# Second attention of an eight-batch transformer block: inverting the row sums on GpSimd instead of VectorE

## The chip, the cores and the metric

The kernel runs on one core of one Trainium2 chip. The metric is the device time of one launch in microseconds (us). The core's engines work through their own instruction streams in order and meet only at semaphores: TensorE (PE in the profile, with its weight loads as PEld), VectorE (DVE), ScalarE (ACT), GpSimd (POOL) and SyncE (SP, which only issues DMA transfers here; POOL issues some too).

## The reference, cut to what matters

For each of 8 batches of 256 rows by 256 columns the block computes

```
h  = attention_A(x)          # 16 heads of 16, softmax, sigmoid gate per head and row, renormalised,
                             # mixed with a field term, output projection
y  = attention_B(h)          # 16 heads of 16, causal mask, softmax, output projection
x1 = x + y
out = x1 + spectral_ffn(x1)  # linear: folded into one 256 x 256 matrix and a bias
```

Both softmaxes divide by a sum over the keys. The change concerns attention B's:

```
scores = einsum('bqhd,bkhd->bhqk', q, k) * d ** -0.5
scores = where(mask, -inf, scores)
attn   = softmax(scores)              # exp(s - max) / row sum
ctx    = einsum('bhqk,bkhd->bqhd', attn, v)
```

The kernel sums exp(s - max) times v and exp(s - max) times ones in the same matmul and multiplies the first by the inverse of the second afterwards.

## The kernel before, in words

**Tiles and steps.** A batch has two tiles of 128 channels (KT = 2). The program is a software pipeline over steps s = -1 to 10, written out by hand in the same order on every engine. Step s has a first half of up to 16 units (SCORE_A: attention A's scores of batch s + 1 for the row maxima, and its transposed scores of batch s for the exponentials) and a second half of up to 12 units (SCORE_B: attention B's scores of batch s - 1 for the maxima, transposed scores of batch s - 2). A unit k is two or four small matmuls into one bank on each side. Step 6 has no projection of a new batch any more, step 7 no attention A maxima, step 8 no first half, and steps 8 to 10 run out the last batches.

**A unit on the engines.** TensorE writes `score` (line 956 for A, 969 and 972 for B) and `scoreT` (986 for A, 1004 for B). VectorE takes the row maxima of `score` (`maxima`, line 669); there are two `score` banks, so the scores of unit k wait for the maxima of unit k - 2. ScalarE takes the exponential of `scoreT` into `prob` (`exps`, line 430), also with two banks. For B, GpSimd then zeroes the later keys (`hide_later_keys`, line 310), and TensorE weighs the values (`weigh`, line 1024). `turn_max` (line 923) and `store_max` (lines 661, 663) bring the maxima into a row that is sent by DMA into Q.

**Normalising B.** For each batch b and tile k: ScalarE copies the even heads' sums out of PSUM (`take_even`, line 438), then `normalise_b` on VectorE works in pieces: piece 0 adds the odd heads (`row_sums`, two operations, line 686), piece 1 swaps halves so that each channel sees its row sum (shuffle, line 690, into `den`), piece 2 inverts it (reciprocal, line 722), piece 3 multiplies (line 726, into `oB`). Each piece adds to the semaphore `norm["B"]`, ten per batch. `leave_out` on TensorE (line 938) multiplies `oB` by the output weights, VectorE adds the residual (line 733), and GpSimd stores the result (`store`, line 353).

**Splitting Q and K of B.** The projections are kept as sums of three bf16 parts, and this runs over three engines in order: ScalarE takes the high part (`split_high`, 416), GpSimd the remainder (`remainders`, 319, tile `rB`), ScalarE the middle part (`split_mid`, 425), GpSimd the low part (`lows`, 328). SyncE's queue sends the high and middle parts, then GpSimd's queue sends the low ones (`stack_low`); TensorE waits for all of them before the second half of the step. On ScalarE `split_mid` of B stands among the exponentials of units 0 and 2 of the first half.

Of the kernel before, what the change touches and what calls it, by code (L numbers as in the profile page):

```python
# [9 lines left out]
ALU = mybir.AluOpType  # L10
# [3 lines left out]
P = 128  # L14
NB, S, E = 8, 256, 256
# [16 lines left out]
NORM = {"A": 14, "B": 10}  # L32
# [37 lines left out]
def there(batch):  # L70

    return 0 <= batch < NB
# [7 lines left out]
def program(nc, d, out):  # L80
    with ExitStack() as ctx:
        def sb(name, shape, dt=F32):
            return ctx.enter_context(nc.sbuf_tensor(name, shape, dt))

        def sem(name):
            return ctx.enter_context(nc.semaphore(name))
# [43 lines left out]
        B = attention("B", 1, 2, stacks_b)  # L130
# [16 lines left out]
        qsq = sb("qsq", [P, 16])  # L147
        qn = sb("qn", [P, 4])
        half = sb("half", [P, 1])
        lcoef = sb("lcoef", [P, 8])  # L150
        rcoef = sb("rcoef", [P, 8])
        bsum = sb("bsum", [P, E])
# [59 lines left out]
        norm = {"A": sem("normA"), "B": sem("normB")}  # L212
# [74 lines left out]
        @block.gpsimd  # L287
        def _(pool):
            for b in range(2):
                pool.dma_start(x[:, b], d["xT"][b]).then_inc(x_in[b], 16)  # L290
            pool.memset(half[:], -0.5).then_inc(consts, 1)
            pool.memset(ones[:], 1.0).then_inc(consts, 1)

            def causal_masks():
                pool.memset(mask[:], 0.0).then_inc(consts, 1)
                pool.wait_ge(consts, 3)

                pool.affine_select(out=mask[:], in_=mask[:], compare_op=ALU.is_ge, fill=MASKED, base=0,
                                   pattern=[[0, 4], [-1, P]], channel_multiplier=1).then_inc(consts, 1)


            def hide_later_keys(b, k):

                pool.wait_ge(t_exp["B"], SCORE_B * b + k + 1)
                tile, i = k // 6, k % 6
                if i < 4:
                    block = prob[0][:, i * 2 * S:(i + 1) * 2 * S].rearrange("p (h s) -> p h s", s=S)[:, :, 0:P]
                else:
                    block = prob[1][:, (i - 4) * 4 * P:(i - 3) * 4 * P].rearrange("p (h s) -> p h s", s=P)
                pool.affine_select(out=block, in_=block, compare_op=ALU.is_ge, fill=0.0, base=0,  # L310
                                   pattern=[[0, 2 if i < 4 else 4], [1, P]], channel_multiplier=-1).then_inc(seen, 1)

            def remainders(n, b):

                att = ATT[n]
                part = att["part"][b % len(att["part"])]
                for c, i in enumerate((1, 0)):
                    pool.wait_ge(high[n], 2 * b + c + 1)
                    pool.tensor_tensor(att["r"][:, i, :], att["f"][:, i, :], part[:, i, 0, :],  # L319
                                       ALU.subtract).then_inc(rest[n], 1)  # L320

            def lows(n, b):

                att = ATT[n]
                part = att["part"][b % len(att["part"])]
                for c, i in enumerate((1, 0)):
                    pool.wait_ge(mid[n], 2 * b + c + 1)
                    pool.tensor_tensor(part[:, i, 2, :], att["r"][:, i, :], part[:, i, 1, :],
                                       ALU.subtract).then_inc(low[n], 1)

            def stack_low(n, b):

                att = ATT[n]
                pool.wait_ge(low[n], 2 * (b + 1))
                at_least(pool, t_mm[n], SCORES[n] * (b - 1))
                pool.tensor_tensor(tick[:], half[0:1, :], half[0:1, :], ALU.add)
                for part, slot, name in STACK:
                    if part == 2:
                        pool.dma_start(att[name][b % 2][slot * HD:(slot + 1) * HD, :, :],
                                       att["part"][b % len(att["part"])][:, "QK".index(name), part, :]  # L340
                                       ).then_inc(low_in[n][b % 2], 16)

            def residual(b):

                pool.wait_ge(xo_in, 16 * (b + 1))
                for k in range(KT):
                    last_add = pool.tensor_tensor(xres[:, k, :], xres[:, k, :], bias_bc[:], ALU.add)
                last_add.then_inc(res_sb, 1)

            def store(b):  # L350

                pool.wait_ge(out_sb, b + 1)
                pool.dma_start(out[b], ybuf[:]).then_inc(y_out, 16)

            pool.wait_ge(consts, 2)
            remainders("A", 0)
            lows("A", 0)
            stack_low("A", 0)
            for b in range(2, NB):
                pool.dma_start(x[:, b], d["xT"][b]).then_inc(x_in[b], 16)  # L360
            causal_masks()
            pool.wait_ge(dve_set, 5)
            pool.tensor_tensor(fst[:, 4:5], fst[:, 3:4], half[0:NB, :], ALU.pow).then_inc(pool_set, 1)
            remainders("A", 1)
            lows("A", 1)
            for s in STEPS:
                if there(s - 1):
                    remainders("B", s - 1)
                    lows("B", s - 1)
                    stack_low("B", s - 1)  # L370
                if s >= 0 and there(s + 2):
                    remainders("A", s + 2)
                    lows("A", s + 2)
                if there(s - 3):
                    if s == 3:
                        pool.wait_ge(cp_set, 20)
                    residual(s - 3)
                    store(s - 3)
                if there(s - 2):
                    pool.dma_start(xres[:], d["xo"][s - 2]).then_inc(xo_in, 16)  # L380
                if there(s + 2):
                    stack_low("A", s + 2)
                if there(s - 2):
                    for k in range(SCORE_B):
                        hide_later_keys(s - 2, k)
                if s == -1:
                    pool.wait_ge(dve_set, 13)
                    pool.tensor_tensor(qn[:, 2:3], qn[:, 0:1], half[:], ALU.pow).then_inc(pool_set, 1)
                    pool.tensor_tensor(qn[:, 3:4], qn[:, 1:2], half[:], ALU.pow).then_inc(pool_set, 1)
            pool.wait_ge(y_out, 16 * NB)  # L390
# [152 lines left out]
        def _(dve):  # L543
# [170 lines left out]
            def normalise_b(b, k, piece):  # L714

                cols, at = slice(k * S, (k + 1) * S), NORM["B"] * b + NORM["B"] // 2 * k
                num, tmp, den = B["pv"][:, 0, cols], B["pv"][:, 1, cols], B["den"][:, cols]
                if piece < 2:
                    row_sums("B", b, k, piece)
                if piece == 2:  # L720
                    dve.wait_ge(norm["B"], at + 3)
                    dve.reciprocal(tmp, den).then_inc(norm["B"], 1)  # L722
                if piece == 3:
                    dve.wait_ge(norm["B"], at + 4)
                    at_least(dve, out_mm, b)
                    dve.tensor_tensor(B["o"][:, k, :], num, tmp, ALU.mult).then_inc(norm["B"], 1)
# [12 lines left out]
            for s in STEPS:  # L739
                for k in range(SCORE_A):  # L740
                    if there(s + 1):
                        tile, pair = k // HT, k % HT
                        maxima("A", s + 1, k, slice(2 * pair, 2 * pair + 2), S, tile)
                    if s == -1:
                        field_k(k)
                    if k == 0 and s > 0 and there(s):
                        gate(s)
                    if k == 1 and there(s - 2):
                        store_max("B", s - 2)
                    if there(s - 3):  # L750
                        if k in (2, 3, 5):
                            normalise_b(s - 3, 1, {2: 0, 3: 1, 5: 3}[k])
                        if k == 3:
                            normalise_b(s - 3, 1, 2)
                        if k == 14:
                            leave_out(s - 3)
                    if there(s) and 11 <= k < 15:
                        normalise_a(s, 0, k - 11)
# [16 lines left out]
                for k in range(SCORE_B):  # L775
# [9 lines left out]
                    if k == 6 and there(s + 1):  # L785
                        store_v_a(s + 1)
                    if there(s - 2):
                        if k in (9, 10, 11):
                            normalise_b(s - 2, 0, k - 9)
                        if k == 11:  # L790
                            normalise_b(s - 2, 0, 3)
                if s == 0:
                    dve.wait_ge(mm_set, 16)
                    dve.tensor_scalar(Weff[:], scoreT[0][:], 1.0 / E, None, ALU.mult).then_inc(cp_set, 1)
# [515 lines left out]
```

## Time and profile before

| what | value |
|---|---|
| time, median of 3 runs | 481.92 us (476.22 to 482.62) |
| the profiled execution | 480.34 us |
| its span, first to last instruction | 478.6 us |
| granted TensorE clock, mean | 0.898 of full speed |
| busy: PE, DVE, ACT, POOL | 398.7, 319.6, 225.3, 170.7 us |
| chain that ended last: PE, DVE, SP's queue, DMA | 47%, 22%, 10%, 8% |
| the same chain, reciprocal of B (line 722) | 3.9% |

Between the span and the time of the same execution lie 1.7 us. The busy shares are means over the set-up (about the first 70 us), the full steps and the run-out, which have different limits; where an engine is late is read from the instructions of a step in order of time. In these a row gives the start, the busy time, the engine, the line, the operation, the tiles, how many instructions were merged, and in square brackets the engine's idle time before it with the instruction that ended it. Rows of merged instructions overlap a little. The seams between steps at which attention B is normalised lie near 192.7, 239.4, 286.5, 334.0, 376.2, 414.9, 444.6 and 462.7 us.

### The profile page before, as it was taken

The page shows a single profiled execution, that of the slowest core. Times are in us where ns is not written, and L with a number is a line of the kernel's source. Part 1 is how long each engine was busy: PE and PEld are TensorE (multiplying, and loading weights), DVE is VectorE, ACT ScalarE, POOL GpSimd, SP SyncE. Part 2 cuts the span into 40 slices and gives each one's busy share as a digit, 9 for nine tenths or more (in the row PEclk, how much of TensorE's full clock was granted, in tenths as well). Part 3 has the DMA queues.
Part 4 walks back from the last instruction along what each step waited for, and adds up shares of the span by engine and source line. Part 5 has one row for each costly group of instructions (what it writes and reads, how often), then busy time and mean ns, then how long its engine had stood idle before and what let it go on. Part 6 is the DMA issues. An engine that isn't in the chain of part 4 may idle for free.

```text
span 478.6 us, 7785 instructions
## 1 busy us (share of the span) xinstructions
PE 398.7 (83%) x2930; PEld 265.2 (55%) x2930; DVE 319.6 (67%) x581; ACT 225.3 (47%) x462; POOL 170.7 (36%) x259
## 2 busy tenths in 40 slices
PE   4897899798888989997998899889789968829671
PEld 3662476576455647665665666556557545616440
DVE  2048596924678678976797679767978855835742
ACT  1610017324814846763676367636644954605340
POOL 1732001212312343535363435343513623443350
PEclk9895589899979989997999799979899997977986
DMA  6996040833874984849183909390911471190010
GB/s 221 287 217 95 0 68 2 102 33 54 112 109 56 107 122 46 95 62 162 16 111 67 154 4 112 69 153 2 120 41 43 63 94 45 30 128 21 12 35 22
DMA packets 34814, 39.45 MB, mean 82 GB/s; under 512 B 7241, under 2 KB 30281, under 8 KB 34777
## 3 DMA queue, kind: packets, MB, share of 16 engines
q1 hardware_dynamic: 31320, 28.47, 40.2%
q0 software_dynamic: 3456, 10.49, 11.5%
q8 instruction: 23, 0.38, 0.4%
q14 instruction: 15, 0.11, 0.1%
HBM read 9.25 MB, written 2.10 MB: 24 GB/s over the span
## 4 chain that ended last, share of the span: by engine, by line
PE 47%; DVE 22%; SPq 10%; DMA 8%; issue 8%; ACT 3%; POOL 2%; DVEq 0%; ACTq 0%; POOLq 0%
PE side L814 8%; PE side L827 8%; PE weighed L1024 5%; SPq L240 5%; DVE nmaxA L669 5%; DMA QB<-partB 5%; PE scoreT L1004 4%; PE score L972 4%; DVE pvB L722 4%; PE score L956 4%; PE score L969 3%; SPq L230 3%; DMA QA<-partA 3%; PE side L938 3%; PE scoreT L986 2%
## 5 line engine op out<-in xcount | busy, mean ns | idle before, releaser
L430 ACT ACTIVATE prob<-scoreT 128x512 f32<-128x512 f32 x224 | 132.5, 602 | 173.0 <-PE scoreT L1004 97.6
L669 DVE TENSOR_REDUCE nmaxA<-score 128x2 f32<-128x512 f32 x128 | 85.4, 679 | 32.8 <-PE score L956 32.2
L669 DVE TENSOR_REDUCE nmaxB<-score 128x2 f32<-128x512 f32 (+1 forms) x96 | 65.2, 684 | 49.7 <-PE score L972 49.4
L310 POOL TENSOR_SCALAR_AFFINE_SELECT prob<-prob 128x256 f32<-128x256 f32 (+1 forms) x96 | 47.0, 495 | 95.6 <-ACT prob L430 95.2
L956 PE MATMUL score<-KA,QA 96*128 96x256 bf16 x256 | 52.9, 293 | 10.7 <-DVE nmaxA L669 7.7
L1004 PE MATMUL scoreT<-QB,KB 98*128 98x256 bf16 (+1 forms) x256 | 41.0, 267 | 15.1 <-DMA QB<-partB 12.6
L986 PE MATMUL scoreT<-QA,KA 98*128 98x256 bf16 x256 | 49.4, 276 | 4.2 <-ACT prob L430 3.6
L969 PE MATMUL score<-mask,identb 128*128 128x256 bf16 (+1 forms) x96 | 33.8, 353 | 9.8 <-DVE nmaxA L669 5.7
L972 PE MATMUL score<-KB,QB 96*128 96x128 bf16 (+1 forms) x256 | 40.5, 267 | 0.0
L319 POOL TENSOR_TENSOR rA<-fA,partA 128x512 f32<-128x512 f32 x16 | 18.4, 1155 | 60.7 <-ACT partA L416 60.7
L1004 PEld LDWEIGHTS scoreT<-QB,KB 98*128 98x128 bf16 x256 | 21.2, 104 | 33.9 <-DMA QB<-partB 13.5
L986 PEld LDWEIGHTS scoreT<-QA,KA 98*128 98x128 bf16 x256 | 22.0, 99 | 28.2 <-issue 10.4
L1024 PE MATMUL weighed<-prob,VA 128*32 128x256 f32 x512 | 36.9, 408 | 0.1
L956 PEld LDWEIGHTS score<-KA,QA 96*128 96x128 bf16 x256 | 23.0, 100 | 25.3 <-DVE nmaxA L669 15.4
L827 PE MATMUL side<-x,w_wqk 128*128 128x256 f32 x128 | 34.5, 404 | 0.4 <-DMA w_wqk<-wqk_in 0.4
L827 PE MATMUL side<-oA,w2qk 128*128 128x256 f32 x128 | 33.2, 385 | 0.3 <-DVE oA L711 0.3
L972 PEld LDWEIGHTS score<-KB,QB 96*128 96x128 bf16 x256 | 25.7, 111 | 9.6 <-issue 4.7
L1024 PE MATMUL weighed<-prob,VB 128*32 128x128 f32 (+1 forms) x512 | 28.3, 340 | 2.2 <-POOL prob L310 2.1
L319 POOL TENSOR_TENSOR rB<-fB,partB 128x512 f32<-128x512 f32 x16 | 18.5, 1169 | 31.2 <-ACT partB L416 31.2
L722 DVE RECIPROCAL pvB<-denB 128x256 f32<-128x256 f32 x16 | 28.0, 1749 | 0.3
L704 DVE RECIPROCAL denA<-pvA 128x256 f32<-128x256 f32 x16 | 27.9, 1742 | 0.1
L827 PEld LDWEIGHTS side<-x,w_wqk 128*128 128x128 f32 x128 | 23.9, 203 | 4.3 <-DVE shiftB L663 0.7
(169 smaller groups left out, 639.5 us busy)
## 6 DMA issues: line engine op xcount, KB each, us to landing
KA<-partA SPq DMA_DIRECT2D x40, 128.0 KB, 4.9
QA<-partA SPq DMA_DIRECT2D x40, 128.0 KB, 4.8
KB<-partB SPq DMA_DIRECT2D x40, 128.0 KB, 4.9
QB<-partB SPq DMA_DIRECT2D x40, 128.0 KB, 5.6
x<-xT_in POOLq DMA_DIRECT2D x8, 256.0 KB, 11.2
G<-Gh SPq DMA_DIRECT2D x16, 128.0 KB
xres<-xo_in POOLq DMA_DIRECT2D x8, 256.0 KB, 5.2
y_out_dram<-ybuf POOLq DMA_DIRECT2D x8, 256.0 KB, 3.6
```

The costliest lines, as they stand in the source:

```text
L310: pool.affine_select(out=block, in_=block, compare_op=ALU.is_ge, fill=0.0, base=0, pattern=[[0, 2 if i < 4 else 4], [1, P]], channel_multi ...
L430: act.activation(prob[unit % 2][:, at:at + 2 * S], scoreT[k % 2][:], ACT.Exp, scale=SCALE).then_inc(t_exp[n], 1)
L669: dve.tensor_reduce(to, score[k % 2][:].rearrange("p (h s) -> p h s", s=cols), AX.X, ALU.max, negate=True).then_inc(s_max[n], 1)
L722: dve.reciprocal(tmp, den).then_inc(norm["B"], 1)
L814: m = pe.matmul(ps, lhsT, rhs, start=i == 0, stop=i == len(terms) - 1)
L827: mm = pe.matmul(ps[:, m * S:(m + 1) * S], weights[:, k, i * E + m * P:i * E + (m + 1) * P], src[:, k, :], start=k == 0 and m == 0, stop=k ...
L956: mm = pe.matmul(score[k % 2][:, i * S:(i + 1) * S], A["Q"][b % 2][0:SHIFT, h, cut(tile)], A["K"][b % 2][0:SHIFT, h, :], start=True, stop= ...
L969: pe.matmul(ps[:].rearrange("p (h s) -> p h s", h=n)[:, :, cols - P:cols], identb[:], mask[:, 0:n, :], start=True, stop=False, skip_group_ ...
L972: mm = pe.matmul(ps[:, i * cols:(i + 1) * cols], B["Q"][b % 2][0:SHIFT, h, cut(tile)], B["K"][b % 2][0:SHIFT, h, 0:cols], start=False, sto ...
L986: mm = pe.matmul(scoreT[k % 2][:, i * S:(i + 1) * S], A["K"][b % 2][0:KDIM, h, cut(unit % KT)], A["Q"][b % 2][0:KDIM, h, :], start=True, s ...
L1004: mm = pe.matmul(ps[:, i * cols:(i + 1) * cols], B["K"][b % 2][0:KDIM, h, cut(keys)], B["Q"][b % 2][0:KDIM, h, S - cols:S], start=True, st ...
L1024: mm = pe.matmul(weighed[tile][32 * g:32 * g + 32, (i + 1) * S - cols:(i + 1) * S], v[b % len(v)][:, keys, tile * PAIRS + g, HD * i:HD * i ...
```

## The change

The reciprocal leaves VectorE. GpSimd computes `den` to the power of -1 instead, in a new function `invert`, with one 128 x 256 instruction per batch and tile. Tile 0 is inverted behind all twelve `hide_later_keys` of the batch, tile 1 in the next step between `remainders("B")` and `lows("B")`. VectorE's pieces 0 and 1 of tile 0 move from units 9 and 10 to units 8 and 9 of the second half; its multiplication moves from unit 11 to unit 1 of the next step's first half. The multiplication of tile 1 moves from unit 5 to unit 6.

```
+            pool.memset(minus[:], -1.0)
...
+            def invert(b, k):
+
+                cols = slice(k * S, (k + 1) * S)
+                pool.wait_ge(norm["B"], NORM["B"] * b + NORM["B"] // 2 * k + 3)
+                pool.tensor_tensor(B["pv"][:, 1, cols], B["den"][:, cols], minus[:].broadcast_to([P, S]), ALU.pow).then_inc(norm["B"], 1)
...
                 if there(s - 1):
                     remainders("B", s - 1)
+                if there(s - 3):
+                    invert(s - 3, 1)
+                if there(s - 1):
                     lows("B", s - 1)
                     stack_low("B", s - 1)
...
                     for k in range(SCORE_B):
                         hide_later_keys(s - 2, k)
+                    invert(s - 2, 0)
...
-                if piece == 2:
-                    dve.wait_ge(norm["B"], at + 3)
-                    dve.reciprocal(tmp, den).then_inc(norm["B"], 1)
...
                     if there(s - 3):
-                        if k in (2, 3, 5):
-                            normalise_b(s - 3, 1, {2: 0, 3: 1, 5: 3}[k])
-                        if k == 3:
-                            normalise_b(s - 3, 1, 2)
+                        if k == 1:
+                            normalise_b(s - 3, 0, 3)
+                        if k in (2, 3, 6):
+                            normalise_b(s - 3, 1, {2: 0, 3: 1, 6: 3}[k])
...
                     if there(s - 2):
-                        if k in (9, 10, 11):
-                            normalise_b(s - 2, 0, k - 9)
-                        if k == 11:
-                            normalise_b(s - 2, 0, 3)
+                        if k in (8, 9):
+                            normalise_b(s - 2, 0, k - 8)
```

GpSimd at the seam of steps 2 and 3, from the last hidden keys (tile `prob`) to the DMA of the low parts (`QB`, `KB`). Before:

```order
L310 AFFINE_SELECT prob<-prob 128x512 x2
L319 TENSOR_TENSOR rB<-fB,partB 128x512 x2
L328 TENSOR_TENSOR partB<-rB,partB 128x512 x2
L336 TENSOR_TENSOR tick<-half 1x1
L339 DMA QB<-partB 16x8x512
L339 DMA KB<-partB 16x8x512
```

And with the change:

```order
L312 AFFINE_SELECT prob<-prob 128x512 x2
L349 TENSOR_TENSOR pvB<-denB,minus 128x256
L321 TENSOR_TENSOR rB<-fB,partB 128x512 x2
L349 TENSOR_TENSOR pvB<-denB,minus 128x256
L330 TENSOR_TENSOR partB<-rB,partB 128x512 x2
L338 TENSOR_TENSOR tick<-half 1x1
L341 DMA QB<-partB 16x8x512
L341 DMA KB<-partB 16x8x512
```

One power operation (line 349) stands ahead of the remainders of B now, and one ahead of its low parts.

VectorE at the same seam, from the row sums of tile 0 to the store of the maxima (`shiftB`). Before:

```order
L686 SCALAR_TENSOR_TENSOR pvB<-weighed,parity,pvB 128x256 x2
L669 TENSOR_REDUCE nmaxB<-score 128x2
L690 STREAM_SHUFFLE denB<-pvB 128x256
L669 TENSOR_REDUCE nmaxB<-score 128x2
L722 RECIPROCAL pvB<-denB 128x256
L726 TENSOR_TENSOR oB<-pvB 128x256
L669 TENSOR_REDUCE nmaxA<-score 128x2
L676 TENSOR_SCALAR Gh<-ecoh 16x256
L669 TENSOR_REDUCE nmaxA<-score 128x2
L661 CAST shiftB<-side 32x128
L663 TENSOR_TENSOR shiftB<-side,shiftB 32x128
```

And with the change:

```order
L698 SCALAR_TENSOR_TENSOR pvB<-weighed,parity,pvB 128x256 x2
L681 TENSOR_REDUCE nmaxB<-score 128x2
L702 STREAM_SHUFFLE denB<-pvB 128x256
L681 TENSOR_REDUCE nmaxB<-score 128x2 x2
L681 TENSOR_REDUCE nmaxA<-score 128x2
L688 TENSOR_SCALAR Gh<-ecoh 16x256
L681 TENSOR_REDUCE nmaxA<-score 128x2
L673 CAST shiftB<-side 32x128
L675 TENSOR_TENSOR shiftB<-side,shiftB 32x128
L735 TENSOR_TENSOR oB<-pvB 128x256
```

The reciprocal is gone, the row sums and the shuffle come one maxima ahead of where they were, and the multiplication stands behind the store of the maxima.

VectorE just behind that, tile 1 of the same batch. Before:

```order
L686 SCALAR_TENSOR_TENSOR pvB<-weighed,parity,pvB 128x256 x2
L669 TENSOR_REDUCE nmaxA<-score 128x2
L690 STREAM_SHUFFLE denB<-pvB 128x256
L722 RECIPROCAL pvB<-denB 128x256
L669 TENSOR_REDUCE nmaxA<-score 128x2 x2
L726 TENSOR_TENSOR oB<-pvB 128x256
```

And with the change:

```order
L698 SCALAR_TENSOR_TENSOR pvB<-weighed,parity,pvB 128x256 x2
L681 TENSOR_REDUCE nmaxA<-score 128x2
L702 STREAM_SHUFFLE denB<-pvB 128x256
L681 TENSOR_REDUCE nmaxA<-score 128x2 x3
L735 TENSOR_TENSOR oB<-pvB 128x256
```

The reciprocal is gone here too, and one more maxima stands between the shuffle and the multiplication.

## Rows read from the trace of the kernel before

**Rows 1.** Stretches: length, busy time of each engine (instructions), granted clock, DMA share, GB/s.

```profile
286.50:298.00 11.50, 10.70 (x94) 7.15 (x87) 11.29 (x19) 8.35 (x19) 7.12 (x9) 1.00 0.90 111
343.90:347.40 3.50, 3.49 (x14) 2.62 (x15) 2.86 (x5) 1.19 (x2) 0.00 (x0) 0.53 0.65 119
```

**Rows 2.** Groups by line and shape: busy, mean ns of one, idle before.

```profile
L722 DVE RECIPROCAL pvB<-denB 128x256 f32<-128x256 f32 x16 | 28.0, 1749 | 0.3
L347 POOL TENSOR_TENSOR xres<-xres,bias_bc 128x256 f32<-128x256 f32 x16 | 11.7, 755 | 0.0
...
L336 POOL TENSOR_TENSOR tick<-half 1x1 f32<-1x1 f32 x16 | 3.0, 189 | 1.0
...
L363 POOL TENSOR_TENSOR fst<-fst,half 8x1 f32<-8x1 f32 x1 | 0.6, 568 | 7.5 <-DVE fst L580 7.5
L388 POOL TENSOR_TENSOR qn<-qn,half 128x1 f32<-128x1 f32 x1 | 0.6, 565 | 22.8 <-DVE lcoef L632 22.8
```

**Rows 3.** VectorE in order of time, seam of steps 4 and 5.

```profile
286.55 1.74 DVE L722 RECIPROCAL pvB<-denB 128x256 f32<-128x256 f32 x1
...
294.07 1.75 DVE L722 RECIPROCAL pvB<-denB 128x256 f32<-128x256 f32 x1
...
296.88 0.41 DVE L726 TENSOR_TENSOR oB<-pvB 128x256 f32<-128x256 f32 x1
```

**Rows 4.** TensorE in order of time, the same seam.

```profile
291.18 0.38 PE L986 MATMUL scoreT<-QA,KA 98*128 98x256 bf16 x2
...
296.43 0.39 PE L956 MATMUL score<-KA,QA 96*128 96x256 bf16 x2 [0.47 <-DVE nmaxA L669]
...
300.36 0.38 PE L956 MATMUL score<-KA,QA 96*128 96x256 bf16 x2
```

**Rows 5.** GpSimd and ScalarE in order of time, the same seam.

```profile
286.88 2.27 POOL L319 TENSOR_TENSOR rB<-fB,partB 128x512 f32<-128x512 f32 x2
...
288.11 0.61 ACT L425 ACTIVATE partB<-rB 128x512 bf16<-128x512 f32 x1
288.88 0.60 ACT L430 ACTIVATE prob<-scoreT 128x512 f32<-128x512 f32 x1 [0.15 <-PE scoreT L986]
```

**Rows 6.** TensorE in order of time, first half of step 6.

```profile
341.22 0.39 PE L956 MATMUL score<-KA,QA 96*128 96x256 bf16 x2 [0.77 <-DVE nmaxA L669]
...
343.91 0.61 PE L956 MATMUL score<-KA,QA 96*128 96x256 bf16 x2 [0.97 <-DVE nmaxA L669]
```

**Rows 7.** SyncE's queue in order of time, step 7.

```profile
379.88 0.60 SPq L240 DMA_DIRECT2D QB<-partB  x1
380.73 1.18 SPq L248 DMA_DIRECT2D QB<-shiftB  x2
```

**Rows 8.** Step 8: GpSimd, SyncE's queue, TensorE; then DMA by line, KB, us to landing.

```profile
415.58 2.50 POOL L319 TENSOR_TENSOR rB<-fB,partB 128x512 f32<-128x512 f32 x2
...
420.55 0.59 SPq L240 DMA_DIRECT2D QB<-partB  x1
...
431.27 0.61 PE L1004 MATMUL scoreT<-QB,KB 98*128 98x256 bf16 x2 [7.41 <-DMA QB<-partB]
...
KB<-partB POOLq DMA_DIRECT2D x8, 128.0 KB, 6.5
```

**Rows 9.** GpSimd and VectorE in order of time, seam of steps 8 and 9.

```profile
442.66 1.73 POOL L310 TENSOR_SCALAR_AFFINE_SELECT prob<-prob 128x256 f32<-128x256 f32 x3 [0.81 <-ACT prob L430]
...
450.42 0.43 DVE L726 TENSOR_TENSOR oB<-pvB 128x256 f32<-128x256 f32 x1
```

**Rows 10.** GpSimd and VectorE in order of time, seam of steps 9 and 10.

```profile
461.81 1.72 POOL L310 TENSOR_SCALAR_AFFINE_SELECT prob<-prob 128x256 f32<-128x256 f32 x3 [0.81 <-ACT prob L430]
...
465.18 0.88 DVE L686 SCALAR_TENSOR_TENSOR pvB<-weighed,parity,pvB 128x256 f32<-128x256 f32 x2
466.09 0.44 DVE L690 STREAM_SHUFFLE denB<-pvB 128x256 f32<-128x256 f32 x1
...
468.36 0.42 DVE L726 TENSOR_TENSOR oB<-pvB 128x256 f32<-128x256 f32 x1
```

More of the change, by code:

```diff
@@ L149, in program @@
         half = sb("half", [P, 1])
+        minus = sb("minus", [P, 1])
         lcoef = sb("lcoef", [P, 8])
```

## The prediction, made before the changed kernel was timed

> **What bounds the kernel now.** I read the stretches first, then each engine in order of time at the eight seams where attention B is normalised, because a mean over the run hides which engine is late where. At a full seam VectorE is busy for 11.29 of 11.5 us and TensorE for 10.70 of the same 11.5 [rows 1]. So VectorE is the later engine there, but TensorE has only 0.8 us to give. The two reciprocals take 1.74 and 1.75 us of VectorE's time [rows 3]. TensorE feels them once, 0.47 us, when the scores of unit 6 wait for a maxima [rows 4]. That is the first thing to see: 28.0 us of reciprocals [rows 2] stand on VectorE's path, and TensorE has its own work for nearly all of that time. Step 6 has no projection of a new batch to fill the time: TensorE waits 0.77 and 0.97 us for maxima [rows 6], and its granted clock then falls to 0.53 for 3.5 us, about the lower of its two levels (1.2 instead of 2.4 GHz) [rows 1]. In the run-out (steps 8 to 10) nothing overlaps any more: the multiplications at 450.42 and 468.36 us end chains that everything waits for [rows 9, 10].
>
> **The price of the power operation, P.** The trace has no 128 x 256 power. It has two small ones on GpSimd: 568 ns on 8 partitions and 565 ns on 128, each for one column, where an addition of one element takes 189 ns [rows 2]. As 8 and 128 partitions cost the same, partitions are worked on side by side and columns decide. An addition of 128 x 256 takes 755 ns [rows 2].
> - Lower end: the columns stream as an addition's do and the extra 0.565 - 0.189 = 0.38 us is paid once: P = 0.755 + 0.38 = 1.1 us.
> - Upper end: every column pays it, 256 x 0.38 = 96 us.
> - I take the nearest row of the same shape on the same engine, the addition, times the ratio of the two one-column rows: 0.755 x 0.565 / 0.189 = 2.3 us (2.26).
>
> The GPSIMD Engine Reference of the Trainium skill (section 7, Performance pitfalls for Q7 kernels) says that a dependent chain of fp32 operations advances one operation in 4 cycles, and its section 3.1 that a longer loop body runs at roughly 3 operations a cycle, at 1.2 GHz. If the whole extra 0.38 us were such a chain (451 cycles, 113 operations), a column would cost 38 cycles and P would be an estimated 8 us, with which the sum below would be about 83 us slower. No run here shows it yet; the rows allow it, since it lies between their ends.
>
> **The change part by part, against the profiled 480.34 us.**
>
> *Full seams (start of steps 3 to 5, three of a kind).* VectorE loses 3.5 us of reciprocals, of which TensorE can take back its 0.47 us wait. The new cost lies on GpSimd. The inversion of tile 0 goes ahead of the remainders `rB`, which now start at once behind the last hidden keys, at 286.88 us [rows 5]. Behind `rB` waits ScalarE's `split_mid` (0.61 us), and behind that in ScalarE's order the exponentials of unit 1 (0.60 us), which ran at 288.88 [rows 5] and which the transposed scores of unit 3 need, at 291.18 [rows 4]. The new time of these exponentials' end is 286.88 + P + 1.14 (half of 2.27) + 0.61 + 0.60 = 289.2 + P, so TensorE waits P - 2.0. For P = 2.3 that is 0.26, and the seam gains 0.47 - 0.26 = 0.2; three give **-0.6 us**. The multiplication of tile 0 stands behind the store of the maxima, later than 286.88 + P, and costs 0.41 us [rows 3] on an engine that has 3.5 us less to do. The inversion of tile 1 delays the low parts' DMA on GpSimd's queue by about P plus the wait for the shuffle, some 5 us; I cost that at nothing, as TensorE needs them only at the second half, over 10 us later; without that cover each step would pay up to those 5 us. The row sums a unit sooner I cost at nothing too, and they gain nothing: tile 0's inversion stands behind all twelve hidden-key operations on GpSimd anyway, so the earlier shuffle only waits longer.
>
> *Step 6.* The two waits of 0.77 and 0.97 us go [rows 6]: **-1.7 us**. The clock could give back up to 3.5 x (1 - 0.53) = 1.6 us more [rows 1]; I keep that as a bound, since the exponentials wait there too.
>
> *Step 7.* SyncE's queue starts the maxima's transfer at 380.73, and was free at 379.88 + 0.60 = 380.48 [rows 7]. VectorE's earlier store of the maxima gains only that: **-0.2 us**.
>
> *Step 8.* TensorE waits 7.41 us until 431.27 for the parts of the last batch [rows 8]. Two routes lead there. Through SyncE's queue the middle parts need `rB`, now at 415.58 + P + 2.50, and 0.6 of ScalarE, so 418.7 + P against 420.55 [rows 8]: P - 1.9 late. Through GpSimd's queue: `rB` ends at 418.1 + P, the inversion of tile 1 at 418.1 + 2P, two subtractions 2.3, about 0.8 for the issues, 6.5 to land [rows 8], so 427.7 + 2P, which is 2P - 3.5 late. With 2.26 this decides: **+1.0 us**.
>
> *Seam of steps 8 and 9.* From the last hidden keys at 442.66 + 1.73 = 444.39 [rows 9] the chain is now P, multiplication 0.43, row sums 0.88, shuffle 0.44, P, multiplication 0.43 [rows 9, 10]: it ends at 446.57 + 2P, before at 450.42 + 0.43 = 450.85. That is 2P - 4.3: **+0.2 us**. The row sums of tile 1 now stand in VectorE's order behind the multiplication of tile 0, which waits for GpSimd; so both inversions are paid in a row.
>
> *Seam of steps 9 and 10.* The same from 461.81 + 1.72 = 463.53: 465.71 + 2P against 468.36 + 0.42 = 468.78 [rows 10], 2P - 3.1: **+1.5 us**.
>
> The sum is -0.6 - 1.7 - 0.2 + 1.0 + 0.2 + 1.5 = +0.2 us, 480.5 us against the profiled 480.34. That execution lies 0.3% under the median of 481.92, so on the median's footing **482 us**: the time doesn't change. About 2% (9.6 us) is what a measurement of this kernel can tell from no change.
>
> **The rivals.**
>
> *Faster.* P at its lower end of 1.1: the full seams gain 1.4, step 6 its 1.7 and 1.6 of clock, step 7 0.2, step 8 nothing (SyncE's queue stays), the last seams 2.0 and 0.8, together -7.8: 474 us on the median's footing. What speaks for it is VectorE's 11.29 busy us of 11.5 [rows 1]; what speaks against more is TensorE's 10.70 in the same stretch. Even the cheapest power doesn't pass 2%; only something outside the sum could. Chance of over 2%: 0.08. The cheap cases below that are part of my forecast.
>
> *Slower: GpSimd pays for this what it pays for other elementwise work.* A two-operand 128 x 256 takes 755 ns on GpSimd [rows 2] and 0.41 us on VectorE [rows 3], a ratio of 1.84. Applied to the reciprocal's 1.749 [rows 2], P = 3.2. Then the full seams lose 0.7 each, 2.2; step 6 keeps 0.5 of its gain, as ScalarE's wait of 1.2 eats the rest; step 7 nothing; step 8 +2.9; the last seams +2.1 and +3.3. Sum +10: 492 us. The place is GpSimd's one stream, in which two inversions in a row stand ahead of what ScalarE, TensorE and the DMA wait for. The point from which it decides is P = 3.1, where the sum passes 9.6 us. From about P = 4.5 a longer chain rules the seams: both inversions and about 7 us of other links (`rB`, split, exponentials, even sums, row sums, maxima, shuffle, multiplication) lie between 286.88 and the scores of unit 9 at 300.36 [rows 4], so a seam pays 2P - 6.5. With P = 6 the five seams of steps 3 to 7 pay 27.5 less the 1.7, and the run-out 8.5, 7.7 and 8.9: +51, 533 us. Chance of P between 3.1 and 6: 0.25. The GPSIMD Engine Reference (section 4.1, Engine selection) advises VectorE for elementwise work as GpSimd is about 2 times slower with two inputs, 1.96 in its section 3.1; the ratio of 1.84 here agrees.
>
> *Much slower: columns overlap only in part.* Half-way between the ends on a scale of ratios, the root of 1.1 x 96 is P = 10: five seams at 13.5 less 1.7, and 16.5, 15.7 and 16.9, together +115: 597 us. Chance 0.13. The page named above gives 8 us, as worked out there, which would be this rival.
>
> *Each column alone.* P = 96: sixteen of them, hidden by some 45 us in all, make the kernel about 2,000 us. For it speaks that the one-column rows show no overlap; against it that the addition's one-column cost of 189 ns falls to 3 ns a column in a stream. Chance 0.06.
>
> **How the numbers follow.** The forecast (P from 1.1 to 3.1, within 2%) has 0.48, faster 0.08, the slower rivals 0.25 + 0.13 + 0.06 = 0.44. The range of 473 to 531 leaves out the two last rivals and the outermost of the first; my forecast's own range is 474 to 491. Faster by over 2%: 0.08, within 2%: 0.48, slower by over 2%: 0.44.
>
> **What would show each step.** The duration of `pvB<-denB,minus` on GpSimd decides most: 2 us fits, 3 us and more is the rival. At the full seams VectorE's busy time should fall from 11.29 to about 8 us and TensorE's 0.47 us wait for `nmaxA` should be gone; a new wait of TensorE for `prob`, behind ScalarE's `partB<-rB`, near unit 3 shows P - 2.0. Step 6 should lose its waits for `nmaxA`. In step 8 the wait for `QB` or `KB` should end about 1 us later against the other work, and the last of it should be a transfer of GpSimd's queue. In the run-out `pvB<-denB,minus` should stand twice in the chain that ended last at either seam. The prediction is wrong if P is far from 2.3, or if GpSimd's power slows VectorE's instructions beside it.

## The result, and the profile after

The changed kernel takes **1100.68 us** (median of 4 runs, 1100.24 to 1102.33) against 479.82 us before (4 runs), a ratio of **2.296 [2.277, 2.314]**. I forecast 482 us, no change, with a range up to 531: the forecast was wrong by 619 us. (Ratios with an interval compare undisturbed runs alone, those at the higher granted clock; medians are over all runs.)

The price of the power operation stands in the groups by line, where the multiplications behind it show the wait (busy, mean ns of one, idle before and what ended it):

```profile
L349 POOL TENSOR_TENSOR pvB<-denB,minus 128x256 f32<-128x256 f32 x16 | 658.2, 41137 | 17.3 <-DVE denB L702 17.3
L735 DVE TENSOR_TENSOR oB<-pvB 128x256 f32<-128x256 f32 x16 | 19.2, 1201 | 621.0 <-POOL pvB L349 621.0
```

One inversion takes 41.14 us, where I had put 2.3. Sixteen are 658.2 us of GpSimd's time; the reciprocals that they replace took 28.0 [rows 2]. The chain that ended last turns over accordingly; before, POOL had 2% of it. Its shares by engine:

```profile
POOL 63%; PE 23%; DVE 6%; issue 3%; ACT 2%; DMA 1%; SPq 1%; POOLq 0%; ACTq 0%; DVEq 0%
```

One seam shows how the time passes on. GpSimd in order of time, start of step 3:

```profile
194.69 41.16 POOL L349 TENSOR_TENSOR pvB<-denB,minus 128x256 f32<-128x256 f32 x1
235.83 2.44 POOL L321 TENSOR_TENSOR rB<-fB,partB 128x512 f32<-128x512 f32 x2
240.79 41.13 POOL L349 TENSOR_TENSOR pvB<-denB,minus 128x256 f32<-128x256 f32 x1 [2.52 <-DVE denB L702]
281.90 2.44 POOL L330 TENSOR_TENSOR partB<-rB,partB 128x512 bf16<-128x512 f32 x2
```

ScalarE, TensorE and VectorE in the same stretch:

```profile
237.00 0.63 ACT L437 ACTIVATE partB<-rB 128x512 bf16<-128x512 f32 x1 [40.98 <-POOL rB L321]
237.54 0.58 ACT L442 ACTIVATE prob<-scoreT 128x512 f32<-128x512 f32 x1
238.02 0.83 ACT L450 ACTIVATE pvB<-weighed,parity 128x256 f32<-128x256 f32 x2
...
238.18 0.61 PE L993 MATMUL scoreT<-QA,KA 98*128 98x256 bf16 x2 [39.13 <-ACT prob L442]
...
235.88 1.38 DVE L735 TENSOR_TENSOR oB<-pvB 128x256 f32<-128x256 f32 x1 [37.78 <-POOL pvB L349]
...
238.88 0.88 DVE L698 SCALAR_TENSOR_TENSOR pvB<-weighed,parity,pvB 128x256 f32<-128x256 f32 x2 [1.02 <-ACT pvB L450]
...
283.99 0.61 PE L963 MATMUL score<-KA,QA 96*128 96x256 bf16 x2 [35.12 <-DVE nmaxA L681]
```

These are the links that the prediction named, in their order: the remainders `rB` wait for the first inversion, ScalarE's split waits for them, the exponentials of unit 1 stand behind it, and TensorE waits 39.13 us for those at unit 3. ScalarE's copies of the even heads' sums of tile 1 (238.02) and VectorE's row sums (238.88) can only come then, the second inversion starts 2.52 us after GpSimd was free, the multiplication of tile 1 waits for it in VectorE's order, and TensorE waits 35.12 us more for the maxima behind that multiplication. The two inversions of a batch stand in one chain.

TensorE itself pays a little as well. Stretches of that seam (length, busy time of PE, PEld, DVE, ACT, POOL, granted clock, DMA share, GB/s):

```profile
197.00:235.80 38.80, 2.04 (x12) 1.37 (x10) 1.06 (x3) 0.00 (x0) 38.80 (x1) 0.56 0.19 21
241.00:283.00 42.00, 7.86 (x54) 5.58 (x52) 3.12 (x4) 6.05 (x12) 42.00 (x2) 0.62 0.08 12
283.90:287.50 3.60, 3.51 (x24) 1.63 (x25) 1.44 (x4) 0.47 (x1) 3.50 (x6) 0.55 0.31 77
```

In the first GpSimd works almost alone, in the second the other engines are busy for 3.1 to 7.9 of 42 us. In the third TensorE works again and has 0.55 of its clock, near the lower of its two levels, so the same two score matmuls take 0.61 us instead of 0.38 [rows 4]. TensorE's busy time is 425.3 us for the same matmuls, 398.7 before.

To see each step's length I take the start of TensorE's transposition of B's maxima (`side<-w_ident,nmaxB`), which comes once a step, from step 2 to step 9:

| | step 2 starts at | step 2 | 3 | 4 | 5 | 6 | 7 | 8 | step 9 to the end |
|---|---|---|---|---|---|---|---|---|---|
| before, us | 152.8 | 41.7 | 46.6 | 47.2 | 47.5 | 42.1 | 38.3 | 28.8 | 33.6 |
| after, us | 154.5 | 41.7 | 124.3 | 124.1 | 124.9 | 120.5 | 110.4 | 106.8 | 193.4 |
| longer by | | 0.0 | 77.7 | 76.9 | 77.4 | 78.4 | 72.1 | 78.0 | 159.8 |
| the prediction's sum with P = 41.14 | | | 75.8 | 75.8 | 75.8 | 74.1 | 75.8 | 78.8 | 157.2 |

(No wait for an inversion falls into step 2.) The last row is the working on record with the measured price put in: 2P - 6.5 a full seam, less 1.7 in step 6, 2P - 3.5 in step 8, and 2P - 4.3 and 2P - 3.1 in the last two seams. It gives 613 us more; the steps are longer by 620.

### The profile page after: what moved, and what is told of

Its sections match the earlier page's. It is cut to its first block, busy times and chain, and to the rows that moved or that the text cites. A ratio compares the mean times of both kernels' runs of the same rounds, so it can differ in the third digit from the quotient of the medians.

```text
span 1100.6 us, 7786 instructions
## 1 busy us (share of the span) xinstructions
PE 425.3 (39%) x2930; PEld 277.2 (25%) x2930; DVE 300.4 (27%) x565; ACT 224.0 (20%) x462; POOL 829.5 (75%) x276
## 4 chain that ended last, share of the span: by engine, by line
POOL 63%; PE 23%; DVE 6%; issue 3%; ACT 2%; DMA 1%; SPq 1%; POOLq 0%; ACTq 0%; DVEq 0%
POOL pvB L349 60%; PE side L821 4%; PE side L834 4%; PE weighed L1031 3%; PE scoreT L1011 2%; PE side L945 2%; PE score L979 2%; PE score L821 1%; POOL rB L321 1%; PE score L963 1%; DVE nmaxA L681 1%; PE score L976 1%; PE scoreT L821 1%; DVE oB L735 1%; PE scoreT L993 1%
## 5 line engine op out<-in xcount | busy, mean ns | idle before, releaser
L349 POOL TENSOR_TENSOR pvB<-denB,minus 128x256 f32<-128x256 f32 x16 | 658.2, 41137 | 17.3 <-DVE denB L702 17.3
L735 DVE TENSOR_TENSOR oB<-pvB 128x256 f32<-128x256 f32 x16 | 19.2, 1201 | 621.0 <-POOL pvB L349 621.0
L993 PE MATMUL scoreT<-QA,KA 98*128 98x256 bf16 x256 | 54.6, 300 | 200.8 <-ACT prob L442 200.1
L945 PE MATMUL side<-WoP,oB 128*128 128x256 f32 x64 | 23.8, 507 | 273.1 <-DVE oB L735 273.1
L963 PE MATMUL score<-KA,QA 96*128 96x256 bf16 x256 | 56.0, 308 | 150.1 <-DVE nmaxA L681 148.7
L945 PEld LDWEIGHTS side<-WoP,oB 128*128 128x128 f32 x64 | 14.3, 248 | 278.7 <-DVE oB L735 276.8
L963 PEld LDWEIGHTS score<-KA,QA 96*128 96x128 bf16 x256 | 25.0, 106 | 163.9 <-DVE nmaxA L681 154.5
L437 ACT ACTIVATE partB<-rB 128x512 bf16<-128x512 f32 x16 | 10.1, 631 | 247.3 <-POOL rB L321 247.3
L1031 PE MATMUL weighed<-prob,VA 128*32 128x256 f32 x512 | 42.0, 455 | 0.1
L834 PE MATMUL side<-x,w_wqk 128*128 128x256 f32 x128 | 38.8, 444 | 0.6 <-DMA w_wqk<-wqk_in 0.6
L330 POOL TENSOR_TENSOR partA<-rA,partA 128x512 bf16<-128x512 f32 x16 | 18.4, 1155 | 23.0 <-ACT partA L437 23.0
```

Source lines behind the costliest of these rows:

```text
L349: pool.tensor_tensor(B["pv"][:, 1, cols], B["den"][:, cols], minus[:].broadcast_to([P, S]), ALU.pow).then_inc(norm["B"], 1)
L834: mm = pe.matmul(ps[:, m * S:(m + 1) * S], weights[:, k, i * E + m * P:i * E + (m + 1) * P], src[:, k, :], start=k == 0 and m == 0, stop=k ...
L945: mm = pe.matmul(side[0][:, m * E:(m + 1) * E], a[:, k, cut(m)], ww[:, k, :], start=piece == 0 and m == 0, stop=piece == 2 * KT - 1 and m ...
L963: mm = pe.matmul(score[k % 2][:, i * S:(i + 1) * S], A["Q"][b % 2][0:SHIFT, h, cut(tile)], A["K"][b % 2][0:SHIFT, h, :], start=True, stop= ...
L993: mm = pe.matmul(scoreT[k % 2][:, i * S:(i + 1) * S], A["K"][b % 2][0:KDIM, h, cut(unit % KT)], A["Q"][b % 2][0:KDIM, h, :], start=True, s ...
L1031: mm = pe.matmul(weighed[tile][32 * g:32 * g + 32, (i + 1) * S - cols:(i + 1) * S], v[b % len(v)][:, keys, tile * PAIRS + g, HD * i:HD * i ...
```

## The experiments

The theory after this result: **the price alone**. The change cost what two inversions of 41.1 us in a chain cost, and neither the new order nor anything else matters beside it. Its rivals: the new order costs something itself; one inversion of each batch is hidden and the other is dear; and, on the price, that it hangs on the values or on the width.

**What a power costs.** Eleven instructions behind the last store of the kernel before, each waiting for the one ahead of it:

```
+            pool.tensor_tensor(A["r"][:, 0, 0:1], B["den"][:, 0:1], inv.broadcast_to([P, 1]), ALU.pow).then_inc(consts, 1)
...
+            pool.tensor_tensor(A["r"][:, 0, 0:S], B["den"][:, 0:S], half[:].broadcast_to([P, S]), ALU.pow).then_inc(consts, 1)
...
+            pool.tensor_tensor(A["r"][:, 0, 0:S], B["den"][:, 0:S], inv.broadcast_to([P, S]), ALU.mult).then_inc(consts, 1)
```

Expected:

> The kernel before, with eleven GpSimd instructions behind the last store, one after another, that write a scratch tile: powers of 1, 2, 4, 16, 64 and 256 columns of the row sums to -1, then 256 columns to -0.5, of ones to -1, of 1.7 to 1, of 16 partitions only, and a multiplication of the same shape. Theory 'each column alone' (two points: 0.565 us for one column, 41.14 us for 256, so 0.41 us fixed and 0.159 us a column): 0.57, 0.72, 1.04, 2.95, 10.6 and 41.1 us, the same 41 us for every value and for 16 partitions, and about 0.75 us for the multiplication. Rival 'the values cost': ones, or the exponents -0.5 and 1, take well under 41 us. Rival 'a step in the width': the first 16 or 64 columns stream at a few ns each and only wide instructions are slow, 64 columns well under 10 us.

GpSimd in order of time, behind the last store:

```profile
478.14 0.56 POOL L396 TENSOR_TENSOR rA<-denB,denA 128x1 f32<-128x1 f32 x1
478.78 0.70 POOL L398 TENSOR_TENSOR rA<-denB,denA 128x2 f32<-128x2 f32 x1
479.57 1.02 POOL L400 TENSOR_TENSOR rA<-denB,denA 128x4 f32<-128x4 f32 x1
480.66 2.89 POOL L402 TENSOR_TENSOR rA<-denB,denA 128x16 f32<-128x16 f32 x1
483.63 10.52 POOL L404 TENSOR_TENSOR rA<-denB,denA 128x64 f32<-128x64 f32 x1
494.23 41.12 POOL L406 TENSOR_TENSOR rA<-denB,denA 128x256 f32<-128x256 f32 x1
535.43 41.12 POOL L408 TENSOR_TENSOR rA<-denB,half 128x256 f32<-128x256 f32 x1
576.63 41.12 POOL L410 TENSOR_TENSOR rA<-fA,denA 128x256 f32<-128x256 f32 x1
617.82 41.23 POOL L412 TENSOR_TENSOR rA<-fA 128x256 f32<-128x256 f32 x1
659.13 41.11 POOL L414 TENSOR_TENSOR rA<-denB,denA 16x256 f32<-16x256 f32 x1
700.31 0.61 POOL L416 TENSOR_TENSOR rA<-denB,denA 128x256 f32<-128x256 f32 x1
```

Lines 396 to 406 are the widths from 1 to 256 columns. They lie on one line, (41.12 - 0.56) / 255 = 0.159 us a column and 0.40 us fixed, with no step in the width. Line 408 has another exponent (-0.5), line 410 ones as the base, line 412 the base 1.7 and the exponent 1, line 414 a row of 16 partitions: all 41.1 to 41.2 us. Each further column costs the same, in a narrow instruction or a wide one; the values, exponents and partition counts tried here don't matter. Line 416 is the multiplication of the same shape, 0.61 us. Both rivals on the price fall.

**The same order without the power.** One word of `invert`:

```
-                pool.tensor_tensor(B["pv"][:, 1, cols], B["den"][:, cols], minus[:].broadcast_to([P, S]), ALU.pow).then_inc(norm["B"], 1)
+                pool.tensor_tensor(B["pv"][:, 1, cols], B["den"][:, cols], minus[:].broadcast_to([P, S]), ALU.mult).then_inc(norm["B"], 1)
```

Expected:

> The changed kernel with a multiplication in place of the power, same shape, place and waits; the row sums are multiplied by -1 instead of inverted, so the inversion is left out. Theory 'price alone' (the sum of the prediction with P = 0.75): the full seams gain 0.47 each, step 6 1.7, step 7 0.2, step 8 nothing, the last seams 2.3 and 1.1 (there the even sums of tile 1 come last): -6.8 us, a ratio of 0.986 to the kernel before. Rival 'the new order costs too' (row sums, multiplications and two more instructions in GpSimd's stream): no gain, a ratio of 1.00 or more.

Measured: 472.07 us against 481.07, a ratio of 0.976 [0.969, 0.983]. The steps from 3 to 8 change by -0.6, -2.0, -1.0, -3.4, +0.1 and +0.3 us and the rest by -3.1, -9.8 in all. So the order itself costs nothing that shows, and the rival falls; the gain is larger than I had worked out (-6.8). The difference lies in steps 3 to 5, -3.6 us where I had put -1.4, and in step 6, -3.4 where I had put -1.7; there the clock that I had kept as a bound comes back. The kernel before has a second trace, in the run of the widths: its steps 3 to 6 agree with the first within 0.2 us, steps 7 and 8 within 0.8. Two stretches of the run with the multiplication, in the columns of above, a full seam and the start of step 6:

```profile
286.50:298.00 11.50, 11.17 (x100) 8.15 (x93) 8.19 (x18) 8.72 (x19) 8.13 (x11) 1.00 0.81 110
334.70:344.00 9.30, 9.07 (x76) 5.79 (x79) 8.42 (x18) 7.25 (x15) 5.94 (x9) 1.00 0.93 119
```

VectorE's 11.29 busy us of 11.5 [rows 1] are 8.19 here, TensorE's 10.70 are 11.17 (the stretches don't begin at quite the same place), and in step 6 the clock stays at its upper level, where it fell to 0.53 before [rows 1].

**A dear and a middling price, in the same place.** The power over the first 16, or 64, of the 256 columns, in place of the line of `invert`; the other columns' row sums stay uninverted:

```
+                part = slice(k * S, k * S + 16)
+                pool.tensor_tensor(B["pv"][:, 1, part], B["den"][:, part], minus[:].broadcast_to([P, 16]), ALU.pow).then_inc(norm["B"], 1)
```

Expected with 16 columns:

> The changed kernel with the power over 16 of the 256 columns only; the other row sums stay as they are. Theory 'price alone' with P = 0.41 + 16 x 0.159 = 2.95: full seams 3 x (2.95 - 2.0 - 0.47) = +1.4, step 6 -0.8, step 7 0, step 8 2P - 3.5 = +2.4, last seams 2P - 4.3 = +1.6 and 2P - 3.1 = +2.8: +7.5 us, a ratio of 1.016. Rival 'the new order costs too': 1.03 or more.

Measured: 486.31 us against 481.07, a ratio of 1.011 [1.006, 1.015], with 2.91 us an instruction. The steps from 3 to 8 change by -0.1, -0.1, 0.0, -0.5, -2.5 and +0.7 us, the rest by +6.2 (expected +1.4 for the first three, -0.8, 0, +2.4 and +4.4). By the medians the kernel is 5.2 us slower, by the steps 3.6, where I expected 7.5. The loss lies where the sum had put most of it, from step 9 on, but step 7 gains 2.5 us that the sum didn't have, and step 8 loses less than it said.

Expected with 64 columns:

> The changed kernel with the power over 64 of the 256 columns only. Theory 'price alone' with P = 0.41 + 64 x 0.159 = 10.6: both inversions of a batch stand in one chain, five seams at 2P - 6.5 = 14.7 less 1.7, step 8 +17.7, last seams +16.9 and +18.1: about +124 us, some 603 us. Rival 'one inversion of a batch is hidden': about half of that, 540 us.

Measured: 610.68 us (one run) against 481.07, +130 us, with 10.54 us an instruction. The steps change by +16.7, +15.6, +15.9, +17.1, +12.0 and +16.1, the rest by +38.1; expected were 14.7 a full seam, 17.7 in step 8 and 35.0 for the rest. That is both inversions in a chain, not half of them.

**One tile alone.** GpSimd inverts tile 0, VectorE's reciprocal tile 1 in unit 3:

```
-                if there(s - 3):
-                    invert(s - 3, 1)
...
+                if piece == 2:
+                    dve.wait_ge(norm["B"], at + 3)
+                    dve.reciprocal(tmp, den).then_inc(norm["B"], 1)
...
+                        if k == 3:
+                            normalise_b(s - 3, 1, 2)
```

Expected:

> The changed kernel with GpSimd's power for tile 0 alone; tile 1 is inverted by VectorE's reciprocal in unit 3 again. Theory 'both inversions of a batch stand in one chain': with P = 41.1 the five full seams wait once, P - 2.0 - 0.5 = 38.6 each, step 8 P - 1.9 = 39.2, and the last seams 444.39 + P + 3.9 - 450.85 = P - 2.5 = 38.6 and P - 1.3 = 39.8: about +311 us, some 791 us, half of what the change cost. Rival 'one of the two is hidden behind the other work': if tile 1's was hidden, tile 0 alone costs nearly all, over 1,000 us; if tile 0's was hidden, under 600 us.

Measured: 786.99 us (one run) against 478.17, +309 us where 311 were expected. Who waited for whom (us in total, times, longest):

```profile
DVE oB L736 <- POOL pvB L349: 310.8, 8, 42.2
ACT partB L435 <- POOL rB L321: 247.4, 6, 42.5
PE scoreT L996 <- ACT prob L440: 200.1, 15, 39.6
```

VectorE's wait for the power is 310.8 us in 8 times; with both tiles it was 621.0 in 16. Steps 3 to 6 are longer by 37.8 to 38.4 us each, about half of what they were with both tiles. Each tile pays its full 41 us less a small slack, and neither is hidden.

**The removal alone, in the old order.** In the kernel before, VectorE multiplies by -1 where it inverted; the inversion is left out:

```
-                    dve.reciprocal(tmp, den).then_inc(norm["B"], 1)
+                    dve.tensor_scalar(tmp, den, -1.0, None, ALU.mult).then_inc(norm["B"], 1)
```

Expected:

> The kernel before, in its own order, with a multiplication by -1 on VectorE in place of its reciprocal, so the inversion is left out. It tells what the removal alone is worth. Theory 'removal, not order': steps 3 to 7 shorten as with GpSimd's multiplication (about 7 us in all) and the last two seams gain twice 1.5 us each, some 6: about -12 us, a ratio of 0.975. Rival 'the gain comes from the earlier row sums and the moved multiplications': steps 3 to 7 shorten by less than 3 us, a ratio of 0.98 or more.

Measured: 468.16 us against 478.17 (13 runs), medians that lie 2.1% apart. The ratio on record, 0.973 [0.965, 0.981], doesn't fit the fastest runs of the two kernels, 462.68 and 465.15 us, so the size of the gain isn't settled by the times. The steps change by -3.2, -0.9, -2.1, -2.7, -1.4 and -0.3, the rest by -4.0. Steps 3 to 7 give 10.4 us in the old order, so the gain doesn't need the earlier row sums or the moved multiplications, and the rival falls. That it is more than with the new order (7.0) doesn't count against that order: 2.5 us of the difference are in step 3, where the granted clock was 1.00 in this trace and 0.93 in the other, and the two traces of the next version, which are of one kernel, differ in step 3 in the same way (1.00 and 0.93, 43.4 and 46.0 us). By the medians of the two versions without an inversion, about 2% is what a cheaper inversion could bring here.

**The reciprocals kept on VectorE, away from the seam.**

```
-                        if k in (2, 3, 5):
-                            normalise_b(s - 3, 1, {2: 0, 3: 1, 5: 3}[k])
-                        if k == 3:
-                            normalise_b(s - 3, 1, 2)
+                        if k == 1:
+                            normalise_b(s - 3, 0, 3)
+                        if k in (2, 3, 7, 8):
+                            normalise_b(s - 3, 1, {2: 0, 3: 1, 7: 2, 8: 3}[k])
...
-                        if k in (9, 10, 11):
-                            normalise_b(s - 2, 0, k - 9)
-                        if k == 11:
-                            normalise_b(s - 2, 0, 3)
+                        if k in (8, 9, 10):
+                            normalise_b(s - 2, 0, k - 8)
```

Expected at first, and for the repetition:

> The kernel before with all its work on VectorE, but the reciprocals moved away from the seam: tile 0's row sums, shuffle and reciprocal in units 8, 9 and 10 of the second half, its multiplication in unit 1 of the next step; tile 1's reciprocal in unit 7 and its multiplication in unit 8. Theory 'the seam is what VectorE is late in': there the 3.5 us of reciprocals leave the stretch in which TensorE waits, and elsewhere VectorE has idle time in every unit: full seams -0.5 to -1.0 each, step 6 -1.7 to -3.4, the run-out as before: -3 to -6.5 us, a ratio of 0.987 to 0.994. Rival 'the wait only moves': the reciprocal holds up other maxima, and TensorE waits there: 1.00 or more.

> The version with the reciprocals moved away from the seam once more, for an interval. In the last look its steps 3 to 6 were shorter by 1.0 to 3.4 us each and its run-out longer by 1.5 in all; its median was 5.6 us under that of the kernel before. Theory 'the seam is what VectorE is late in': 4 to 9 us faster again, a ratio of 0.981 to 0.992. Rival 'scatter between chips and runs': the ratio's interval holds 1.00.

Measured: 472.56 us (8 runs) against 478.17 (13 runs), and in the repetition 473.8 (12) against 480.46 (17), medians that lie 1.2 and 1.4% apart. But the ratio with an interval, from the repetition, is 1.001 [0.991, 1.011]: the three best runs of the kernel before, at 466.9 to 473.1 us, are as good as the six best of this one. The interval holds 1.00, as the rival of the repetition had it, so a gain isn't settled by the times. The profiles show one in its place: steps 3 to 6 are shorter by 3.2, 1.0, 2.2 and 3.4 us in one and 0.7, 2.0, 1.0 and 3.4 in the other, and step 8 is longer by 1.2 and 1.5. Steps 4 to 6 together gain 6.5 and 6.4 us. With the inversion left out they gained 6.4 on GpSimd and 5.8 on VectorE. So in these steps it is enough that the reciprocals leave the seam. From step 9 on, where leaving out the inversion gained 3.1 and 4.0 us, the move gains nothing that repeats (+0.3 and -0.5). VectorE around the same seam, first profile:

```profile
280.53 1.74 DVE L722 RECIPROCAL pvB<-denB 128x256 f32<-128x256 f32 x1
...
292.79 0.69 DVE L669 TENSOR_REDUCE nmaxA<-score 128x2 f32<-128x512 f32 x1 [0.61 <-PE score L954]
293.40 1.74 DVE L722 RECIPROCAL pvB<-denB 128x256 f32<-128x256 f32 x1
295.06 0.63 DVE L669 TENSOR_REDUCE nmaxA<-score 128x2 f32<-128x512 f32 x1
...
296.95 0.69 DVE L669 TENSOR_REDUCE nmaxA<-score 128x2 f32<-128x512 f32 x1 [0.33 <-PE score L954]
```

and TensorE's scores of unit 6 there:

```profile
292.37 0.38 PE L954 MATMUL score<-KA,QA 96*128 96x256 bf16 x2
```

Between the reciprocals VectorE waits for TensorE again (0.61), and the 0.47 us wait of TensorE at unit 6 [rows 4] is gone. Before the third maxima behind the second reciprocal VectorE waits for TensorE again (0.33). That the wait only moves is not what these profiles show.

## Why the prediction was wrong, point by point

- **The step that failed is the price: "I take the nearest row of the same shape on the same engine, the addition, times the ratio of the two one-column rows: 0.755 x 0.565 / 0.189 = 2.3 us (2.26)".** It measured 41.14 us, 18 times as much. The ratio of two one-column instructions compares mostly fixed costs: of the power's 0.56 us only 0.16 is the column, and the addition's 0.189 is hardly a column at all. A further column of the power takes 0.159 us; a column of the wide addition takes about 3 ns (755 / 256). The term that scales (the column) had to be told from the term that doesn't, and with one width in the trace that couldn't be done; the honest answer was the range between the ends.
- **The ends held.** 1.1 and 96 us contain 41.1. The upper end is 2.3 times too high, since it took the whole 0.38 us over an addition for the column's cost; 0.22 of it is fixed. So the rival *Each column alone* describes what happened, at less than half of its price, and its 6% were far too few: my range of times ended near P = 6, where the trace ruled out nothing up to 96.
- **My argument against that rival was wrong.** I held against it that the addition's 189 ns falls to 3 ns a column in a stream. That tells of additions only: a power's columns cost no less in a wide instruction than in a narrow one, as the widths from 1 to 256 show.
- **The estimate from the Trainium skill.** My reading of the GPSIMD Engine Reference of the Trainium skill (sections 3.1 and 7), a chain of dependent operations with overlapping columns, had given an estimated 8 us. The measurement, 41.1 us, decides against that reading. The advice of its section 4.1, Engine selection, to use VectorE for elementwise work, agrees with the result: the reciprocal takes 1.75 us on VectorE [rows 2]. The distance here is a factor of 23, though, where that section has about 2 for additions, multiplications and maxima of two inputs.
- **The path was right, once the price is put in.** My sum for 2.3 us costed the second inversion at nothing at the full seams; what held is the chain that I had named for P above 4.5: two inversions in a row at every seam, by way of `rB`, the split, the exponentials of unit 1 and the even sums: 2P - 6.5 gives 75.8 us a seam, 72.1 to 78.4 were measured. Steps 6 and 7 miss their terms by +4.3 and -3.7 us, which cancel by luck. The terms of the last two seams give 157.2, measured 159.8. With 64 columns and with one tile alone the same terms come within 6 us of 130 and within 3 us of 309. With 16 columns, where the shorter terms rule, they gave 7.5 us and 5.2 were measured.
- **The gain was under-sized.** Without the price the change gains 2.4%, with an interval from 1.7 to 3.1, where my cheapest case had 1.6% (-7.8 us): VectorE's relief shortens the full seams by 0.6 to 2.0 us rather than 0.5. The point that TensorE has little to give was right, and that the clock in step 6 comes back, which I kept as a bound, was too: 3.4 us there, 1.7 + 1.6 with the bound.
- **VectorE beside the power.** The prediction named a slower VectorE beside GpSimd's power as a sign of being wrong. The maxima of A took 0.68 us in the mean, before and after. The multiplications took 1.20 us in the mean, 0.72 before, where I had put 0.41; the one at 235.88 in the seam above took 1.38 beside GpSimd's subtraction, after the power had ended. That is small against 41 us.
- **The row sums a unit sooner** bring nothing, as said: GpSimd starts the inversion of tile 0 at 194.69 in the profile above, directly behind the last hidden keys, over 2 us after the shuffle.

## What to carry to other kernels

A price that the trace shows for one column only bounds the wide instruction between one column's worth and all of them. When the ends lie a factor of almost 90 apart, the range has to hold both, and a kernel of a few lines with two widths settles it before a schedule is built on it. Work out which chain an instruction would stand in all the same: with the chain known, the measured price gave the new time to 1%.

When an engine is busy for all of a seam, look at whether the operation can move within its own engine, to units where that engine waits, before it moves to another: the two reciprocals of 1.75 us found room one unit earlier and four units later, without a new engine in the chain, and steps 4 to 6 became as short as with no inversion at all, though what that gains in the whole time stayed open here.

## What the runs showed of the hardware that was not expected

GpSimd's power costs 0.40 us and 0.159 us a column, from 1 to 256 columns, for exponents of -1, -0.5 and 1, for different bases, and for 16 partitions as for 128. Its multiplication of the same 128 x 256 takes 0.61 us, so the wide power is 67 times dearer, while for one column the power takes 0.56 us and an addition of one element 0.19 us, a factor of 3.
